# A Macaron block on eight cores: head 0 stacked by the engines, the second key stack copied by ScalarE, units moved within the heads' steps

## The chip, the cores and the metric

One Trainium2 chip, eight cores, one launch. The time is the device time of the slowest core, in microseconds.

## The reference, cut to what matters

`x` is 2 x 1024 x 128 (float32). `ffn` is a gated channel mix of one step back in time, `LN` a layer norm without weights.

```python
x = x + 0.5 * ffn(LN(x))          # sigmoid(xr Wr) * (square(relu(xk Wk)) Wv)
x = x + attn(LN(x))               # 16 heads of 64, rotary, causal, softmax(q k / 8)
x = x + 0.5 * ffn(LN(x))
```

Queries and keys have a bias and a rotation: each pair of columns becomes `a cos - b sin`, `b cos + a sin`. The scores are large, so the kernel keeps them exact to nearly float32: it works with a rounded part ("head") and what is left ("rest") of each operand.

## The kernel before, in words

Four cores share one batch. Each core takes the queries of 8 pieces of 33 positions (`NQ` = 264 with one before each piece) and all 1024 keys of its batch. It runs the first FFN for all 1024 positions and 8 more, attention for its queries, and the last FFN for its queries.

**Front.** `statistics`, `normalize` (L601), `transpose_group` (L816) and the FFN go in three groups of tokens: 8, 512 and 512. `update_residual` (L640, L643) writes the FFN's result to `X`. GpSimd computes `rstd` (`norm_scale`, L386, L389), the changed value weights (L406 to L412) and the rests of the weights (`weight_rests`, L416). TensorE multiplies value by output weights for 16 heads (L872), ScalarE copies them to `VO` (L511). VectorE and GpSimd fill the first 32 rows of `KB` and `QB` (L626, L396).

**Units.** A unit is a quad of four heads (`g`) and one of three kinds (`u`): queries (264 columns), or keys 0 to 511 or 512 to 1023. TensorE fills a bank for each of two halves with three matmuls (`project`, L902); VectorE multiplies each bank with two tables (`products`, L681, four instructions a unit) into `rt[:, n % 2]`; GpSimd adds pairs (`rotate`, L441), ScalarE rounds the sums (`round_unit`, L534), GpSimd takes the rests (L445). One unit, `QUICK_UNIT`, is added and split by VectorE (`rotate_quickly`, L692, L696). Six units (`FIRST_UNITS`) come ahead of the heads; the other six stand in the heads' steps by `UNIT_AT`: at 1, 2, 3 and 5, 6, 7, in the order query, key, key.

**Stacks.** SP stacks the parts by transfers. `stack_queries` stores a quad's query parts to DRAM (L322) and loads them in three (L331 to L333). `stack_keys` moves each head's four parts to `KS` (L350) and its two heads once more to `KB` (L353), in rings of five heads.

**A head.** `first_scores` (L916, L927) multiply `KS` by `QS` in three parts, with the mask, and need `k_loaded` and `q_loaded`. ScalarE's `begin_max` (L543) copies the first block, VectorE's `maximum` (L710, seven instructions) goes on in `col_max`; `transpose_max` (L954), `reduce_max` (L715), `max_rows` (L960) and `shift_rows` (L727) put the negated maximum in `QB`. `second_scores` (L938) add the products of `KB` and `QB` to the same banks, then ScalarE takes `exponentials` (L552), TensorE `weigh_tokens` (L975), ScalarE copies (L559), TensorE `project_out` (L992) and VectorE `add_output` (L735, L742).

**The order.** Every engine works through its instructions in the order written out by hand; a wait holds all that stands behind it. Step h of TensorE is: second scores of h; a unit's first half; `weigh_tokens(h-1)` part 0; first scores of h+1, part 2; the unit's second half; part 1 of weighing; first scores of h+2, part 0; the maximum's transposes of h+1; part 2 of weighing; rows; first scores of h+2, part 1; output of h-2. VectorE's step is: output of h-3, products of half 0, last maximum of h+1, products of half 1, reduction of h+1, first maximum of h+2, shift, middle maxima of h+2. ScalarE's: exponentials of h, `begin_max(h + 2)`, rounding of the unit of step h-1, copy of the weighted tokens of h-1.

## Time and profile before

| | us |
|---|---|
| median of 3 runs | 184.25 (183.28 to 195.55) |
| profiled execution | 183.11 |
| its span, slowest core (3) | 181.2 |
| spans of the eight cores | 178.3 to 181.2 |

The profile is that of core 3. "Busy" counts an engine's own instructions; PEld is the load of weights beside the matmuls; "SPq" is the time in which SP issues a transfer. In a row of the order of time, the bracket at the end says how long the engine was idle and what ended that. The granted clock is a share of TensorE's 2.4 GHz.

### The profile page before, as it was taken

The numbers are of one execution on the slowest core, as the hardware profiler recorded it, in microseconds if no ns is written. First come the engines' busy times: TensorE is split into PE (matmuls) and PEld (weight loads), VectorE is DVE, ScalarE is ACT, GpSimd is POOL, SyncE is SP. The second block draws the span as 40 slices with busy tenths as digits, with TensorE's granted clock in tenths as the row PEclk, the third lists the DMA queues.
The fourth block names the chain that finished last, engine by engine and source line by source line (L and its number), as shares of the span: only waits on it lengthen the run. The fifth ranks groups of instructions, "written<-read, shape, count | busy, mean of one in ns | idle before, by whom it ended". The sixth has DMA issues, their size and how long they took to land.

```text
span 181.2 us, 2977 instructions; the slowest of 8 cores (178.3 to 181.2 us)
## 1 busy us (share of the span) xinstructions
PE 150.8 (83%) x984; PEld 131.1 (72%) x984; DVE 128.0 (71%) x347; ACT 61.9 (34%) x139; POOL 68.0 (38%) x82
## 2 busy tenths in 40 slices
PE   0269939959718578999999999999999999999891
PEld 0144629938506476987999999999999999998461
DVE  1978897676998586377796989896677766644432
ACT  3044320350331363321534433355334334334011
POOL 3640398323956908230848530848300000000100
PEclk9999995555895855599999999999999999999998
DMA  4999940000459996579978599976789600000001
GB/s 125 246 158 189 309 199 5 0 0 0 112 124 241 206 208 134 153 157 247 223 165 211 136 267 211 207 179 151 175 199 211 144 2 4 0 0 0 4 0 30
DMA packets 12834, 24.15 MB, mean 133 GB/s; under 512 B 2728, under 2 KB 8979, under 8 KB 12435
## 3 DMA queue, kind: packets, MB, share of 16 engines
q1 hardware_dynamic: 12819, 23.96, 56.1%
q8 instruction: 8, 0.13, 0.3%
q14 instruction: 7, 0.06, 0.1%
HBM read 8.93 MB, written 2.43 MB: 63 GB/s over the span
## 4 chain that ended last, share of the span: by engine, by line
PE 50%; SPq 15%; DMA 13%; DVE 9%; POOL 6%; issue 4%; ACT 1%; DVEq 0%
PE PS L975 18%; DMA bv<-in_bv 8%; PE PS L992 7%; SPq L350 6%; PE PS L938 6%; PE PS L916 6%; PE PS L902 4%; SPq L353 3%; DMA KS<-parts_k 3%; PE PS L954 2%; DVE rt L681 2%; DVE XN L601 2%; PE PS L822 2%; POOL parts_k L408 2%; DVE rt L692 2%
## 5 line engine op out<-in xcount | busy, mean ns | idle before, releaser
L975 PE MATMUL PS<-early,XN 128*128 128x264 f32 (+7 forms) x256 | 46.5, 317 | 0.0
L710 DVE TENSOR_TENSOR early<-PS,early 128x231 f32<-128x231 f32 (+6 forms) x112 | 32.8, 293 | 12.5 <-PE PS L927 7.8
L975 PEld LDWEIGHTS PS<-early,XN 128*128 128x128 f32 x256 | 38.2, 194 | 2.0
L441 POOL TENSOR_TENSOR rt<-rt 128x512 f32<-128x512 f32 (+1 forms) x22 | 23.3, 1081 | 21.1 <-DVE rt L681 21.1
L916 PE MATMUL PS<-QS,KS 128*128 128x264 f32 (+7 forms) x128 | 28.0, 324 | 0.4 <-DMA KS<-parts_k 0.4
L552 ACT ACTIVATE early<-PS 128x496 f32<-128x496 f32 (+1 forms) x48 | 21.0, 503 | 17.0 <-PE PS L938 17.0
L681 DVE SCALAR_TENSOR_TENSOR rt<-PS,b_all,rope_k 128x512 f32<-128x512 f32 x32 | 22.2, 743 | 2.0 <-PE PS L902 1.8
L916 PEld LDWEIGHTS PS<-QS,KS 128*128 128x128 f32 x128 | 21.6, 210 | 1.5 <-DMA KS<-parts_k 0.7
L902 PE MATMUL PS<-xs,ws 128*128 128x512 f32 x48 | 17.6, 507 | 5.1 <-DVE rt L681 5.1
L445 POOL TENSOR_TENSOR parts_k<-rt,parts_k 128x512 f32<-128x512 f32 x14 | 18.0, 1306 | 6.9 <-ACT parts_k L534 6.9
L543 ACT ACTIVATE early<-PS 128x264 f32<-128x264 f32 x16 | 6.3, 392 | 38.2 <-PE PS L927 38.2
L938 PE MATMUL PS<-QB,KB 96*128 96x264 f32 (+7 forms) x128 | 18.7, 291 | 0.2 <-DVE QB L727 0.2
L938 PEld LDWEIGHTS PS<-QB,KB 96*128 96x128 f32 x128 | 17.3, 208 | 0.4 <-issue 0.3
L902 PEld LDWEIGHTS PS<-xs,ws 128*128 128x128 f32 x48 | 11.0, 248 | 7.8 <-DVE rt L681 5.8
L460 POOL TENSOR_TENSOR var_eps<-mv,eps 88x3 f32<-88x3 f32 x1 | 0.2, 188 | 42.9 <-DVE mv L788 42.9
L715 DVE TENSOR_REDUCE neg_max<-PS 88x3 f32<-88x384 f32 x16 | 8.8, 552 | 8.9 <-PE PS L954 8.9
L992 PE MATMUL PS<-VO,Y 128*88 128x130 f32 x96 | 14.0, 282 | 0.8 <-ACT Y L559 0.5
L742 DVE SCALAR_TENSOR_TENSOR XQ<-PS,recip,XQ 88x128 f32<-88x128 f32 x48 | 13.8, 341 | 1.1 <-POOL XQ L456 0.5
L816 PE MATMUL PS<-ident,XN 128*128 128x128 f32 (+2 forms) x18 | 5.0, 418 | 10.0 <-DVE XN L601 10.0
L992 PEld LDWEIGHTS PS<-VO,Y 128*88 128x88 f32 x96 | 10.9, 158 | 1.2 <-issue 0.6
L534 ACT ACTIVATE parts_k<-rt 128x512 fp32r<-128x512 f32 x16 | 9.6, 628 | 6.2 <-POOL rt L441 4.0
L601 DVE TENSOR_SCALAR XN<-X,mv,rstd 128x128 f32<-128x128 f32 (+2 forms) x18 | 9.6, 685 | 2.9 <-POOL rstd L389 2.6
(103 smaller groups left out, 207.6 us busy)
## 6 DMA issues: line engine op xcount, KB each, us to landing
KS<-parts_k SPq DMA_DIRECT2D x64, 128.0 KB, 2.9
KB<-parts_k SPq DMA_DIRECT2D x32, 128.0 KB, 2.8
q_scratch<-parts_q SPq DMA_DIRECT2D x16, 132.0 KB, 2.4
QS<-q_scratch SPq DMA_DIRECT2D x8, 264.0 KB, 4.2
rope_k<-in_rope_k SPq DMA_DIRECT2D x1, 2048.0 KB, 18.4
QB<-q_scratch SPq DMA_DIRECT2D x4, 264.0 KB, 4.8
rt<-in_w SPq DMA_DIRECT2D x1, 1024.0 KB, 6.1
rope_q<-in_rope_q SPq DMA_DIRECT2D x1, 528.0 KB, 14.2
```

Source lines behind the costliest of these rows:

```text
L441: pool.tensor_tensor(place[:, 2 * half, :], place[:, 2 * half, :], place[:, 3 - 2 * half, :], ALU.add).then_inc(sums_ready, 1)
L445: pool.tensor_tensor(unit_parts(g, u, 2 + half), place[:, 2 * half, :], unit_parts(g, u, half), ALU.subtract).then_inc(part_rests_ready, 1)
L552: act.activation(PT[:, h % 2, PART_START[part]:PART_START[part] + n], PS[:, bank_of(h, part), 0:n], ACT.Exp).then_inc(exps_ready, 1)
L601: done = dve.tensor_scalar(target[rows, t, :], source[rows, t, :], mv[rows, t, 0:1], rstd[rows, t:t + 1], ALU.subtract, ALU.mult)
L681: dve.scalar_tensor_tensor(out=rt[:, n % 2, 2 * half + k, cols], in0=PS[:, fill_bank(fill), cols], scalar=b_all[:, g, what:what + 1], in1= ...
L710: dve.tensor_tensor(place, PS[:, bank_of(h, part), start:start + cols_of(b)], place, ALU.max).then_inc(max_steps, 1)
L742: dve.scalar_tensor_tensor(out=XQ[:, t, :], in0=bank[:, t, 0:E], scalar=recip[:, h % 2, t:t + 1], in1=XQ[:, t, :], op0=ALU.mult, op1=ALU.a ...
L902: done = pe.matmul(place, weights[:, a, :], tokens[:, b, :], start=(n == 0), stop=(n == 2))
L916: pe.matmul(bank[:, start:start + cols_of(b) + extra(b)], KS[:, slot, b * P:(b + 1) * P], QS[:, h % Q_RING, b * PITCH - extra(b):], start= ...
L938: done = pe.matmul(bank[:, start:start + cols_of(b) + extra(b)], KB[:, slot, b * P:(b + 1) * P], QB[:, h % Q_RING, b * PITCH - extra(b):], ...
L975: done = pe.matmul(PS[:, Y_BANK, b * PITCH:NQ], XN[:, b, :], PT[:, h % 2, col:col + cols_of(b)], start=(b == 0), stop=(b == PARTS[2][-1][0]))
L992: done = pe.matmul(PS[0:QT, out_bank(h), t * OUT_PITCH:(t + 1) * OUT_PITCH], Y[:, h % 2, t * QT:(t + 1) * QT], VO[:, h, :], start=True, st ...
```

## The change

It alters seven things. (1) The residual's product stays in PSUM, GpSimd's work on the value weights is cut in four and waits for normalizations, the weights are rounded later, the memsets of `QB` and `KB` go; the rows for the maximum are now rows 64 to 66 of `QB`, against a row of ones in `KB` that comes by one transfer. (2) The tables and weights are loaded in another order, the key table in two. (3) Four units come ahead of the heads: (0,0), the query unit (0,1), (0,2) and the query unit (1,1); `UNIT_Q` is now 1, key units are 0 and 2. The pairs of (0,1) and (0,2) are added by TensorE (`SUMMED_UNITS`), and split by VectorE out of PSUM. (4) Head 0's slots of `KS`, `QS` and `QB` are written by GpSimd, ScalarE and VectorE instead of transfers. (5) `KB` is copied from `KS` by ScalarE for each head. (6) The value products stand behind the first units and head 0's first scores; matmuls on a zero tile (`keep_busy`) stand among them. (7) Units stand at steps 0, 1, 2, 3, 4, 6, 7 and 8; in steps 0 to 4 both halves come right after the second scores, and heads 1 and 4 (`LATE_HEADS`) have their first scores, parts 0 and 1, in step 0 and step 3.

```diff
-AUX = 32
+AUX = DK
-UNIT_Q = 0
-FIRST_BANKS = (MAX_BANK, PROJ_BANK, Y_BANK)
-FIRST_UNITS = [(g, u) for g in range(2) for u in range(UNITS)]
-QUICK_UNIT = (0, 2)
-UNIT_AT = {QUAD * g - 7 + u: (g, u) for g in range(2, QUADS) for u in range(UNITS)}
+UNIT_Q = 1
+FIRST_BANKS = (MAX_BANK, PROJ_BANK, Y_BANK, MAX_BANK, PROJ_BANK, MAX_BANK, PROJ_BANK, Y_BANK)
+SEQUENCE = [(0, 0), (0, UNIT_Q), (0, 2)] + [(g, u) for g in range(1, QUADS) for u in (UNIT_Q, 0, 2)]
+FIRST_UNITS = SEQUENCE[:4]
+SUMMED_UNITS = [(0, UNIT_Q), (0, 2)]
+SUM_BANKS = ((0, 1), (3, 4))
+VO_BANKS = (3, 3, 4, 3)
+LATE_HEADS = (1, 4)
+EARLY_STEPS = 5
+UNIT_AT = dict(zip((0, 1, 2, 3, 4, 6, 7, 8), SEQUENCE[4:]))
...
@@ sync: stack_keys and the order
+                    if h == 1 and a == 0:
+                        sp.wait_ge(pe_heads_ready, 4)
+                    elif h == 1 and a == 2:
+                        sp.wait_ge(part_rests_ready, 2 * pool_units(0, 0))
+                        sp.wait_ge(pe_rests_ready, 3)
...
+                    elif h and h % QUAD == 0 and a == 0:
+                        sp.wait_ge(part_heads_ready, pool_heads(g, UNITS - 1, 1))
                     elif h % QUAD == 0 and a == 2:
                         sp.wait_ge(part_rests_ready, 2 * pool_units(g, UNITS - 1))
                     sp.dma_start(KS[HALF * a:HALF * (a + 1), slot, :].bitcast(F32),
                                  parts_k[rows, g % 2, a, :]).then_inc(k_loaded[slot], 16)
-                for a in range(2):
-                    sp.dma_start(KB[AUX + HALF * a:AUX + HALF * (a + 1), slot, :].bitcast(F32),
-                                 parts_k[rows, g % 2, a, :]).then_inc(kb_loaded[slot], 16)
...
+            keep_queries_tokens()
+            sp.wait_ge(pe_rests_ready, 2)
+            for h in range(1, QUAD):
+                store_query(0, h)
+            sp.wait_ge(q_stored, q_stores(1))
+            load_queries(0, 1)
@@ gpsimd
+            for g in range(QUADS):
+                weight_rests(g)
             norm_scale(1, 0, GROUP_TILES[0], rows_of(1, GROUP_TILES[0][0]))
             norm_scale(1, 1, GROUP_TILES[1], rows_of(1, GROUP_TILES[1][0]))
+            pool.wait_ge(normalized, 5)
+            pool.wait_ge(value_weights_loaded, 32)
+            pool.tensor_copy(wv_first[:, :], wv[:, :, 0]).then_inc(value_weights_ready, 1)
+            pool.wait_ge(value_weights_ready, 1)
+            value_weights(0)
+            value_weights(1)
             norm_scale(1, 2, GROUP_TILES[2], rows_of(1, GROUP_TILES[2][0]))
-            weight_rests(3)
+            pool.wait_ge(normalized, 6)
+            value_weights(2)
+            value_weights(3)
...
+                if (g, u) == (0, 0):
+                    pool.wait_ge(sums_ready, 2)
+                    for half in range(2):
+                        pool.wait_ge(part_heads_ready, pool_heads(g, u, half))
+                        pool.tensor_tensor(KS[DK + HALF * half:DK + HALF * (half + 1), 0, 0:CHUNK],
+                                           place[0:HALF, 2 * half, :], unit_parts(g, u, half)[0:HALF, :],
+                                           ALU.subtract).then_inc(first_key_rests, 1)
+                        pool.wait_ge(first_key_rests, half + 1)
+                    for half in range(2):
+                        pool.tensor_copy(KS[HALF * half:HALF * (half + 1), 0, 0:CHUNK],
+                                         unit_parts(g, u, half)[0:HALF, :]).then_inc(first_key_heads, 1)
...
@@ scalar
+            def copy_key_heads(h):
+                if h == 0:
+                    act.wait_ge(first_head_rounded, 6)
+                    act.wait_ge(first_key_heads, 2)
+                else:
+                    act.wait_ge(k_loaded[h % K_RING], k_loads(h))
+                if h >= K_RING:
+                    act.wait_ge(shifted, score_no(h - K_RING, 3))
+                act.activation(KB[0:DK, h % K_RING, :], KS[0:DK, h % K_RING, :], ACT.Copy).then_inc(kb_copied, 1)
...
+            copy_vo(0)
+            round_unit(0, 0)
+            round_summed(0)
+            act.wait_ge(part_rests_ready, 2)
+            act.wait_ge(first_head_rounded, 4)
+            round_summed(1)
             begin_max(0)
+            copy_vo(1)
+            copy_key_heads(0)
+            copy_vo(2)
+            copy_vo(3)
+            act.activation(warm[:, :], eps[0:1, 0:1], ACT.Exp)
             for h in range(H):
                 exponentials(h)
+                if h + 1 in LATE_HEADS:
+                    begin_max(h + 1)
+                if h + 1 < H:
+                    copy_key_heads(h + 1)
                 if h == 0:
                     round_unit(*FIRST_UNITS[-1])
+                if h in (1, 2):
+                    round_unit(*UNIT_AT[h - 1])
+                if h + 2 < H and h + 2 not in LATE_HEADS:
+                    begin_max(h + 2)
+                if h > 2 and h - 1 in UNIT_AT:
                     round_unit(*UNIT_AT[h - 1])
@@ vector
-                dve.tensor_tensor(X[rows, places, :], X[rows, places, :], XN[rows, places, :],
+                dve.tensor_tensor(X[rows, places, :], values, X[rows, places, :],
                                   ALU.add).then_inc(residual_updated, 1)
...
+            split_tokens(0)
+            split_tokens(1)
+            normalize(1, 2, *group(1, 2), X, XN)
+            products(0, 0, 0)
+            split_tokens(2)
+            products(0, 0, 1)
+            products(0, UNIT_Q, 0)
+            products(0, UNIT_Q, 1)
+            products(0, 2, 0)
+            split_summed(0)
+            products(0, 2, 1)
+            split_first_head(0)
+            split_first_head(1)
+            split_summed(1)
...
+                if h + 1 in LATE_HEADS:
+                    maximum(h + 1, 0)
+                    maximum(h + 1, 1)
                 if h in UNIT_AT:
                     products(*UNIT_AT[h], 0)
+                    if h < EARLY_STEPS:
+                        products(*UNIT_AT[h], 1)
                 if h + 1 < H:
                     maximum(h + 1, 2)
-                if h in UNIT_AT:
+                if h in UNIT_AT and h >= EARLY_STEPS:
                     products(*UNIT_AT[h], 1)
@@ tensor
+            transpose_group(1, 0)
+            transpose_group(1, 1)
+            keep_busy(9, 3)
+            project(0, 0, 0)
+            keep_busy(3, 3)
+            transpose_group(1, 2)
+            project(0, 0, 1)
+            keep_busy(4, 3)
+            project(0, UNIT_Q, 0)
+            project(0, UNIT_Q, 1)
+            value_products(0)
+            project(0, 2, 0)
+            begin_sums(0)
+            end_sums(0)
+            project(0, 2, 1)
+            begin_sums(1)
+            end_sums(1)
+            for half in range(2):
+                project(*FIRST_UNITS[-1], half)
+            keep_busy(4, 2)
...
             for part in range(3):
                 first_scores(0, part)
+            value_products(1)
+            value_products(2)
             transpose_max(0)
-            first_scores(1, 0)
+            value_products(3)
             max_rows(0)
-            first_scores(1, 1)
             for h in range(H):
                 second_scores(h)
+                if h + 1 in LATE_HEADS:
+                    first_scores(h + 1, 0)
+                    first_scores(h + 1, 1)
                 if h in UNIT_AT:
                     project(*UNIT_AT[h], 0, h)
+                if h < EARLY_STEPS:
+                    if h in UNIT_AT:
+                        project(*UNIT_AT[h], 1, h)
+                    first_scores(h + 1, 2)
```

## Rows read from the trace of the kernel before

**Rows 1.** The page: busy time of the engines, granted clock in 40 slices.

```profile
PE 150.8 (83%) x984; PEld 131.1 (72%) x984; DVE 128.0 (71%) x347; ACT 61.9 (34%) x139; POOL 68.0 (38%) x82
...
PEclk9999995555895855599999999999999999999998
```

**Rows 2.** Stretches: length, busy PE PEld DVE ACT POOL, PEclk, DMA share, GB/s.

```profile
65.75:71.67 5.92, 5.11 (x27) 4.43 (x26) 4.45 (x12) 3.13 (x6) 3.17 (x3) 0.50 0.83 180
71.67:80.49 8.82, 8.61 (x50) 8.03 (x49) 4.85 (x14) 2.26 (x5) 3.22 (x4) 0.67 0.53 134
80.49:88.20 7.71, 7.21 (x52) 6.47 (x53) 5.79 (x15) 2.64 (x7) 1.25 (x2) 1.00 1.07 236
88.20:95.23 7.03, 7.00 (x56) 6.47 (x54) 6.33 (x18) 3.04 (x7) 4.67 (x5) 1.00 0.80 183
95.23:100.87 5.64, 5.61 (x50) 5.36 (x49) 3.88 (x14) 3.00 (x7) 5.01 (x5) 1.00 0.67 167
100.87:107.22 6.35, 6.32 (x56) 6.07 (x55) 5.57 (x18) 2.08 (x5) 2.91 (x4) 1.00 0.93 224
...
50.60:55.00 4.40, 0.00 (x0) 0.00 (x0) 4.30 (x7) 1.26 (x2) 1.63 (x1) 0.84 0.68 144
```

**Rows 3.** Order of time and groups, the start: start us, us, instruction.

```profile
21.36 3.60 POOL L408 TENSOR_TENSOR parts_k<-parts_k,wv_first 64x2048 f32<-64x2048 f32 x1
21.38 4.13 DVE L643 TENSOR_TENSOR X<-X,XN 128x512 f32<-128x512 f32 x1
...
28.85 3.02 DVE L601 TENSOR_SCALAR XN<-X,mv,rstd 128x128 f32<-128x128 f32 x4 [0.92 <-POOL rstd L389]
...
32.51 0.69 DVE L643 TENSOR_TENSOR X<-X,XN 128x512 f32<-128x512 f32 x1
...
L601 DVE TENSOR_SCALAR XN<-X,mv,rstd x18: 307/342/2091, 5.7 to 37.6; 128x128 f32<-128x128 f32 x16, 40x128 f32<-40x128 f32 x1, 8x128 f32<-8x128 f32 x1
...
L872 PE MATMUL PS<-parts_k 64*128 64x128 f32 x32 | 7.2, 423 | 0.0
```

**Rows 4.** Order of time, the way to head 0's second scores.

```profile
59.16 0.75 PE L916 MATMUL PS<-QS,KS 128*128 128x264 f32 x2
...
60.56 2.41 DVE L710 TENSOR_TENSOR early<-PS,early 128x231 f32<-128x231 f32 x7 [2.15 <-ACT early L543]
...
65.78 1.90 PE L938 MATMUL PS<-QB,KB 96*128 96x264 f32 x8
```

**Rows 5.** Groups by shape: busy us, mean ns, idle before.

```profile
L681 DVE SCALAR_TENSOR_TENSOR rt<-PS,b_all,rope_k 128x512 f32<-128x512 f32 x32 | 22.2, 743 | 2.0 <-PE PS L902 1.8
...
L445 POOL TENSOR_TENSOR parts_k<-rt,parts_k 128x512 f32<-128x512 f32 x14 | 18.0, 1306 | 6.9 <-ACT parts_k L534 6.9
...
L534 ACT ACTIVATE parts_k<-rt 128x512 fp32r<-128x512 f32 x16 | 9.6, 628 | 6.2 <-POOL rt L441 4.0 <-DVE rt L692 2.2
...
L534 ACT ACTIVATE parts_q<-rt 128x264 fp32r<-128x264 f32 x8 | 3.2, 421 | 8.5 <-POOL rt L441 8.5
```

**Rows 6.** Order of time, heads 3 to 5's steps.

```profile
90.25 1.40 DVE L681 SCALAR_TENSOR_TENSOR rt<-PS,b_all,rope_k 128x512 f32<-128x512 f32 x2
...
91.57 0.73 DVE L710 TENSOR_TENSOR early<-PS,early 128x99 f32<-128x99 f32 x3
...
95.26 1.08 PE L938 MATMUL PS<-QB,KB 96*128 96x264 f32 x8
95.78 1.29 ACT L552 ACTIVATE early<-PS 128x496 f32<-128x496 f32 x3 [0.84 <-PE PS L938]
...
98.82 0.39 ACT L543 ACTIVATE early<-PS 128x264 f32<-128x264 f32 x1 [1.76 <-PE PS L927]
...
99.81 2.52 POOL L445 TENSOR_TENSOR parts_k<-rt,parts_k 128x512 f32<-128x512 f32 x2 [0.63 <-ACT parts_k L534]
```

**Rows 7.** Head 4's first scores, and all transfers of the key stack.

```profile
85.58 0.50 PE L916 MATMUL PS<-QS,KS 128*128 128x264 f32 x2 [0.44 <-DMA KS<-parts_k]
...
DMA to landing us min/median/max: 2.3/2.9/4.8
```

More of the change, by code:

```diff
@@ L99, in unit_no @@
 def unit_no(quad, unit):
-    return UNITS * quad + unit
+    return SEQUENCE.index((quad, unit))
 def pool_units(quad, unit):
-    return unit_no(quad, unit) + 1 - ((quad, unit) > QUICK_UNIT)
+    return sum(1 for x in SEQUENCE[:unit_no(quad, unit) + 1] if x not in SUMMED_UNITS)
 def macaron(nc, x_in, halo_in, w_in, b_in, wv_in, wo_in, bv_in, bo_in, rope_k_in, rope_q_in, wr_t, wk_t, wv_t, mu_in,
@@ L655, in _, with split_tokens @@
             update_residual(2)
-            normalize(1, 2, *group(1, 2), X, XN)
-            for g in range(3):
+            def split_tokens(g):
                 n = BLOCKS if g == 0 else CHUNK
@@ L675, in products @@
                     else:
-                        dve.wait_ge(part_rests_ready, 2 * pool_units(*before))
+                        dve.wait_ge(part_rests_ready, 2 * pool_units(*SEQUENCE[n - 2]))
                 dve.wait_ge(filled, fill + 1)
                 what = half if u == UNIT_Q else 2 + half
-                table = rope_q[:, :, :] if u == UNIT_Q else rope_k[:, :, (u - 1) * CHUNK:u * CHUNK]
-                for k in range(2):
-                    dve.scalar_tensor_tensor(out=rt[:, n % 2, 2 * half + k, cols], in0=PS[:, fill_bank(fill), cols],
+                table = rope_q[:, :, :] if u == UNIT_Q else rope_k[:, :, tokens_of(u)]
@@ L743, in add_output @@
                                              in1=XQ[:, t, :], op0=ALU.mult, op1=ALU.add).then_inc(outputs_added, 1)
-            dve.wait_ge(tables_loaded, 32)
-            dve.wait_ge(weight_rests_ready, QUADS)
-            for unit in FIRST_UNITS[:-1]:
-                for half in range(2):
-                    products(*unit, half)
-                if unit == QUICK_UNIT:
-                    rotate_quickly()
             dve.wait_ge(mask_loaded, 64)
@@ L771, in _ @@
                     reduce_max(h + 1)
-                if h + 2 < H:
+                if h + 2 < H and h + 2 not in LATE_HEADS:
                     maximum(h + 2, 0)
@@ L775, in _ @@
                     shift_rows(h + 1)
-                if h + 2 < H:
+                if h + 2 < H and h + 2 not in LATE_HEADS:
                     maximum(h + 2, 1)
@@ L994, in project_out, with value_products @@
                 done.then_inc(outputs_ready, 1)
-            for unit in FIRST_UNITS:
-                for half in range(2):
-                    project(*unit, half)
+            def value_products(g):
+                if g == 0:
+                    pe.wait_ge(value_weights_ready, 2 + QUADS)
+                    pe.wait_ge(output_weights_loaded, 16)
+                    pe.wait_ge(query_rests_ready, 3)
+                elif g == 1:
+                    pe.wait_ge(pe_rests_ready, 3)
+                elif g == 2:
+                    pe.wait_ge(pe_rests_ready, 4)
+                else:
+                    pe.wait_ge(vo_ready, 2)
+                for k in range(QUAD):
+                    h = QUAD * g + k
+                    done = pe.matmul(PS[:, VO_BANKS[g], k * E:(k + 1) * E], wv[:, h, :], wo[:, h, :],
+                                     start=True, stop=True)
+                done.then_inc(vo_summed, 1)
@@ L1027, in _ @@
                     max_rows(h + 1)
-                if h + 2 < H:
+                if h + 2 < H and h + 2 not in LATE_HEADS:
                     first_scores(h + 2, 1)
```

342 lines of the change are left out of this document (200 added, 142 removed).

## The prediction

> **What bounds the kernel now.** I read the page first, then the stretches between fixed points, then the order of time around the first head, then one whole step, and last the key transfers. The page gives two facts: TensorE is busy 83% of the span, and the granted clock is at the lower of its two levels only in the first 45% of it [rows 1]. From 88 us on TensorE is practically never idle: 7.00 of 7.03, 5.61 of 5.64 and 6.32 of 6.35 us [rows 2]. The second scores of heads 0 to 6 begin at 65.78, 71.67, 80.49, 88.20, 95.23, 100.87 and 107.22; a step without a unit takes 5.64 us, with a query unit 6.35, with a key unit 7.03 (bounds and lengths of the stretches in [rows 2]). So there are two ways to a shorter span: start head 0 earlier, or take holes out of the five first steps. Ahead of head 0 the work is a chain over VectorE, GpSimd, ScalarE and transfers: 50.6 to 55.0 us has no matmul at all [rows 2], and the first scores begin only at 59.16 [rows 4].
>
> I fix points: T0 is the start of second_scores(0), now 65.8, and T5 that of head 5, now 100.9. After T5 both kernels have the same TensorE work: one query unit, two key units, eleven heads, the tail. Today T5 to the end is 181.2 - 100.9 = 80.3 us.
>
> **Part 1: the way to head 0.** Removed: (a) the addition of the residual, 128x512 with both operands in SBUF, which took 4.13 us beside GpSimd's 3.60 us subtraction and 0.69 us where GpSimd was free [rows 3]; with the product in PSUM and GpSimd's work cut in four I take 0.70, saving 3.4. (b) Normalizations beside GpSimd: 3.02 us for the four of one group [rows 3]; the new GpSimd waits for `normalized`, so I take four times the median of all, 4 x 0.342 = 1.4 [rows 3], saving 1.6 (the longest, 2.09, is the one that was held). (c) The two memsets (VectorE's 4.33 us lies beside other work; I take 0, at most its own length). (d) The value products, 7.2 us of TensorE [rows 3], move behind: one group stands among the first units, three after the first scores of head 0. (e) Four stores, three loads and six stacking transfers of head 0 become engine work.
> At the first of these the Trainium skill bears, page "SBUF — State Buffer", section "Who interferes with whom": a VectorE instruction with two SBUF inputs and a GpSimd instruction that reads SBUF exclude each other for a whole instruction. By that rule it would be 0.7 as soon as one operand is in PSUM; by the mean of the two rows 2.4, and the sum would be 1.7 worse.
>
> Now I follow the new order. The residual of group 1 is updated at 21 instead of 25.5; keys, gates and values of group 2 follow it (23.3 to 24.4 on TensorE, before 27.3 to 29.4), GpSimd's scale for group 1 at 24.1 after the four weight rests, normalization to 25.4, the update and statistics of group 2 to 28.0, scale 29.3, normalization 30.5. Then VectorE: two products of (0,0) 1.4 us [rows 5], the transposes and copies of group 2 beside them, split_tokens(2) to 33.6, two more products to 35.1. From here GpSimd is the longer chain: two sums of 1.27, two first-head rests of 32x512, which I take at the full 1.3 since the cost goes by columns, two copies of 0.6, two whole rests of 1.3 [rows 5]: 35.1 + 2.5 + 2.6 + 1.2 + 2.6 = 44.0. ScalarE waits for these before it may overwrite that place (`part_rests_ready, 2`), then rounds the summed key unit twice and copies head 0's rows twice, 4 x 0.63 = 2.5 [rows 5]: 46.5. VectorE (1.4 for each pair of products, splits 0.44 and 0.69) is ready by 46. So first_scores(0) begin at 46.5 instead of 59.16.
> From there to T0 took 6.6 us [rows 4]: 1.4 to the first maximum, 2.4 of maxima, 2.8 for transposes, reduction, rows, shift and what stood among them. Now three groups of value products stand between, 0.9 us each at the upper and 1.8 at the lower clock (the row's 7.2 us for four is at the lower) [rows 3]. At the upper clock they hide behind the maxima and T0 = 52.2; at the lower transposes wait for two of them, rows for the third, and T0 = 55.6. I take 53.0, nearer to the first, since fillers stand ahead. Gain 12.8.
>
> **Part 2: the first five steps.** They hold four key units and one query unit, before two and one (the first units are four instead of six), and two heads' first scores come late. Prices: two products 1.40, the last three maxima 0.73 [rows 6]; the four ahead of them 2.41 - 0.73, less a gap of 0.2, 1.5 [rows 4]; from the last maximum to the next second scores 2.0 (2.8 for head 0 with first scores at the lower clock among it [rows 4]), and 2.5 where an output projection stands there too (2.9 in the old step 3, 92.30 to 95.23, where TensorE was full [rows 2, 6]).
> Step 0: the first scores of head 1 begin after second_scores(0); ScalarE's exponentials come before its begin_max, which ends at 2.9; four maxima to 4.4, four products to 7.2, last maxima to 7.95, then 2.0. VectorE sets this, so the clock matters little: 10.0 to 10.8, taken 10.2.
> Step 1 is TensorE's: 6.8 at the upper clock; wholly at the lower (1.2 GHz) up to 12.2, since the eight matmuls of second scores took 1.90 there and 1.08 at the upper [rows 4, 6]. The old step 1 had a mean clock of 0.67 in 8.82 us, so 5.8 us at 0.50 and the rest at 1.00 [rows 2]; a little better than that is taken, 8.3, since its projections are dense.
> Steps 2 and 3: the keys of head 4. From T2: exponentials to 1.85 (second scores at 95.23, first exponential 95.78, 1.29 long [rows 6]), the new copy of the second key stack 64x1024, which no row shows. ScalarE needs 0.42 for 264 columns and 0.63 for 512 [rows 5], so 1.05 for 1024 (bounds 0.63 and 1.26). Then unit (1,2) is rounded 2.9 to 4.05, GpSimd's rests end at 6.0 to 6.1, the last transfer is issued at 6.65 and lands 2.5 later (rows: 2.3 to 4.8, median 2.9, with second-stack transfers in the queue [rows 7]): 9.15. Step 2 itself needs 5.5, so TensorE waits about 2.7 in step 3, before `first_scores(4, 0)`. From there VectorE is the chain: begin_max done at 1.0, four maxima 1.5, four products 2.8, last maxima 0.75, then 2.5: 8.55. T2 to T4 is 17.7; now these two steps cost 7.71 + 7.03 = 14.7.
> Step 4: both halves' products ahead of the last maximum put it 1.4 later than in the old step (its end was 92.30, 4.1 after the start [rows 2, 6]), and half of that was slack: 7.7 instead of 7.03.
> Sum: T5 = 53.0 + 10.2 + 8.3 + 17.7 + 7.7 = 96.9. Before: 100.9. Of 12.8 us gained, 8.8 are paid back.
>
> **Part 3: later key units.** Units (2,2) and (3,2) stand one step later than before, though heads 8 and 12 are due where they were. The old step 4 shows the chain from its start at 95.23: rounding behind begin_max (98.82), GpSimd's rests from 99.81 to 102.33 [rows 6], which is +7.1; issue of the two last parts +7.7, landing 2.5, so +10.2. A head's first scores stand 3.0 after a step's start (begin_max at 98.82 waited for them, 3.6 after 95.23, and they and the mask take 0.6 [rows 6]), 0.7 more where a query unit is in the step (6.35 - 5.64): head 8's are due at 5.64 + 3.7 = 9.3, head 12's at 5.64 + 3.0 = 8.6. Waits 0.9 + 1.6 = 2.5 us on TensorE, which has no slack there. The copies of the key stack by ScalarE, 16 x 1.05, cost nothing: in a step without a unit ScalarE waited 1.76 for begin_max [rows 6]; without that cover 0.3 a step, 5 in all at most. The 32 transfers removed sit on no path from T5 on.
>
> **Sum.** 181.2 - (100.9 - 96.9) + 2.5 = 179.7 of span. The profiled execution took 183.1, 1.9 more than its span, so 181.6. That execution lies 1.1 under the median of the three runs shown; I leave the forecast on the profiled one's footing. What a measurement here tells from no change is about 2%.
>
> **The rivals.**
> A, the head start stays. The keys of head 4 and of 8 and 12 are in time, steps go at TensorE's or VectorE's rate: T0 52.2, steps 10.0, 6.8, 5.5, 9.45, 7.7, so T5 = 91.7, end 172.0, time 173.9. For it: the queue carries a third fewer stacking transfers, and waits shrink wherever the step before is longer. Against it: the rounding can't come before begin_max and the key copy in ScalarE's order, whatever the transfers do. Between A and the forecast lie all mixtures.
> B, slower: the wait for head 4's keys lowers the clock. An idle stretch of 50.6 to 55.0 ended with the clock at 0.5, while a wait of 0.44 at 85.1 left it at 1.00 [rows 2, 7]. The hole of about 2.7 us and the thin step after it lie between. If it falls there, steps 3 and 4 are TensorE's at 12.5 each, about 5 more after the wait; with T0 at 55.6 the time is 181.6 + 2.6 + 5 = 189. It decides if this hole does what the one of 4.40 us did, and not what the one of 0.44 did.
> The Trainium skill, "TensorE: Matmul & The Clock Gate", section "HAM oscillation — how this bites in real kernels", says the same mechanism in general: a long enough wait makes the next stretch start cold. The trace agrees at 50.6 to 55.0.
> C, the start isn't much earlier: the GpSimd chain of eight instructions on the way to head 0 (9 us) or ScalarE's order behind it comes 5 us later than I put it, T0 at 58: 186.6.
>
> **Chances.** Forecast 0.42 (own range 179 to 186), A and its mixtures 0.35, B 0.15, C 0.08. The range 174.5 to 188 leaves out less than half of A's lower side and of B's upper. Faster by over 2% (under 179.6): A's 0.33 and 0.05 of the forecast, 0.38. Slower: 0.19, from B and C. Within 2%: 0.43.
>
> **What would show it.** Right: second_scores(0) near 53; a wait on KS of about 3 us ahead of head 4's first scores; steps 0 and 3 near 10 us or more with VectorE as releaser; waits on KS for heads 8 and 12; the residual addition at 0.7. Wrong: head 4's keys without a wait (then A), a granted clock of 0.5 after 75 us (then B), first scores of head 0 after 50 (then C).

## The result and the profile after

The changed kernel takes 192.33 us (median of 5 runs, 191.30 to 192.81), the kernel before 185.18 in the same session: a ratio of 1.0456 with the interval 1.0408 to 1.0503, so 4.6% slower. Forecast was 181.6, with 174.5 to 188. The profiled execution took 191.3, its slowest core (core 3) spans 189.5; before it was 183.1 and 181.2. In some executions the cores of one die run slower together; the ratios leave such executions out, as do the times given for the last experiment, where three of six are like that.

The page after, busy time and granted clock, against [rows 1]:

```profile
PE 162.2 (86%) x1020; PEld 136.4 (72%) x1020; DVE 116.0 (61%) x350; ACT 78.8 (42%) x162; POOL 67.6 (36%) x85
...
PEclk9999999999555859996999999999975699999998
```

TensorE is busy 11.4 us longer, with 36 matmuls more. These are 20 matmuls on the zero tile (39 take 9.4 us, 19 took 4.4 before) and the 16 that add the pairs of two units (5.8 us), so most of the 11.4 is added work. The row of the clock shows two shifts that go against each other: the stretch at the lower level ahead of head 0 (slices 6 to 9 before, counted from 0) is gone, and a new one stands late, in slices 29 to 31, where the kernel before had nines.

The stretches between the starts of second scores, core 3, against [rows 2] (length, busy PE, PEld, DVE, ACT, POOL, PEclk, DMA share, GB/s). They are steps 0 to 4, then step 10, step 11, and the tail from head 12 on:

```profile
54.66:65.08 10.42, 8.33 (x40) 7.16 (x40) 7.68 (x19) 4.80 (x10) 5.39 (x6) 0.66 0.22 54
65.08:74.89 9.81, 9.57 (x47) 8.48 (x48) 5.58 (x14) 4.25 (x8) 4.96 (x4) 0.67 0.38 83
74.89:80.92 6.03, 5.96 (x45) 5.39 (x46) 4.13 (x12) 3.65 (x7) 2.71 (x3) 1.00 0.18 38
80.92:93.78 12.86, 9.75 (x64) 8.67 (x63) 7.39 (x19) 4.03 (x9) 2.74 (x5) 0.87 0.67 147
93.78:101.46 7.68, 7.37 (x56) 6.47 (x55) 6.53 (x17) 4.04 (x8) 3.93 (x4) 1.00 0.62 148
133.83:142.97 9.14, 7.17 (x50) 6.79 (x49) 4.49 (x15) 3.00 (x6) 1.44 (x2) 0.83 0.74 164
142.97:152.03 9.06, 9.03 (x49) 8.48 (x48) 3.39 (x12) 3.21 (x6) 0.00 (x0) 0.60 0.31 69
152.03:189.50 37.47, 32.64 (x238) 27.65 (x236) 18.49 (x66) 13.43 (x27) 1.05 (x2) 0.98 0.02 5
```

Read as a ledger against the kernel before: T0 is 54.66 instead of 65.8, 11.1 us gained. The five first steps take 46.8 instead of 35.1 (65.8 to 100.9 [rows 2]), so T5 is 101.46 instead of 100.87: the head start is given back in full. From T5 to head 10 both kernels differ by 0.7 us more. Then steps 10 and 11 take 18.2 where they took 11.25, 7.0 us more, and that is nearly the whole of the difference of 8.3 between the spans. The two steps in the kernel before:

```profile
132.53:138.15 5.62, 5.59 (x50) 5.34 (x49) 3.87 (x14) 2.08 (x5) 0.00 (x0) 1.00 0.91 203
138.15:143.78 5.63, 5.60 (x50) 5.35 (x49) 3.88 (x14) 2.08 (x5) 0.00 (x0) 1.00 0.78 176
```

What TensorE waited for, in total, times, longest (the view of waits, core 3):

```profile
PE PS L1046 <- DMA KS<-parts_k: 5.4, 3, 3.0
PE PS L1046 <- ACT KS L613: 2.5, 1, 2.5
PE PS L1086 <- DVE early L843: 1.5, 2, 1.2
```

The first row is three waits for a key stack in KS: 3.01 us for head 4, 0.47 for head 8, 1.97 for head 12. All eight cores have these three, 4.7 to 5.9 us in sum. The second is the wait for head 0's rounded stacks, at 46.16.

The order of time around the update of the residual, head 0, head 4 and head 12:

```profile
17.31 4.96 POOL L458 TENSOR_TENSOR ws<-rt,ws 128x512 fp32r<-128x512 f32 x4 [7.32 <-ACT ws L572]
...
21.20 0.69 DVE L749 TENSOR_TENSOR X<-PS,X 128x512 f32<-128x512 f32 x1
...
46.16 0.46 PE L1046 MATMUL PS<-QS,KS 128*128 128x264 f32 x2 [2.46 <-ACT KS L613]
...
47.46 3.56 PE L1142 MATMUL PS<-parts_k 64*128 64x128 f32 x16
...
54.66 1.89 PE L1070 MATMUL PS<-QB,KB 67*128 67x264 f32 x8 [0.61 <-DVE QB L858]
...
76.56 1.05 ACT L625 ACTIVATE KB<-KS 64x1024 fp32r<-64x1024 f32 x1
77.51 1.14 ACT L596 ACTIVATE parts_k<-rt 128x512 fp32r<-128x512 f32 x2
...
78.21 2.49 POOL L516 TENSOR_TENSOR parts_k<-rt,parts_k 128x512 f32<-128x512 f32 x2 [4.37 <-ACT parts_k L596]
...
85.00 0.56 PE L1046 MATMUL PS<-QS,KS 128*128 128x264 f32 x2 [3.01 <-DMA KS<-parts_k]
...
86.17 1.56 DVE L843 TENSOR_TENSOR early<-PS,early 128x231 f32<-128x231 f32 x4 [3.90 <-ACT early L637]
...
132.05 1.15 ACT L596 ACTIVATE parts_k<-rt 128x512 fp32r<-128x512 f32 x2
...
132.76 2.51 POOL L516 TENSOR_TENSOR parts_k<-rt,parts_k 128x512 f32<-128x512 f32 x2 [0.65 <-ACT parts_k L596]
...
139.04 0.50 PE L1046 MATMUL PS<-QS,KS 128*128 128x264 f32 x2 [1.97 <-DMA KS<-parts_k]
```

Behind the last of these rows the clock falls. Core 3 and core 4 from 142 to 150, one stretch of the same program on two cores:

```profile
142.00:150.00 8.00, 8.00 (x35) 7.58 (x35) 2.65 (x10) 2.77 (x5) 0.00 (x0) 0.50 0.46 101
...
142.00:150.00 8.00, 7.97 (x67) 7.65 (x66) 5.85 (x21) 4.44 (x10) 0.00 (x0) 1.00 0.58 127
```

In these 8 us, both full, core 3 makes 35 matmuls at 1.2 GHz and core 4, the only one whose clock stayed at 2.4 GHz, makes 67. Core 4 has the shortest span, 185.4 against up to 189.5. Its own wait for head 12's keys was not shorter but the longest of the eight:

```profile
139.78 0.49 PE L1046 MATMUL PS<-QS,KS 128*128 128x264 f32 x2 [2.23 <-DMA KS<-parts_k]
```

The seven cores that fell had waited 1.40 to 1.97 us, and then ran at 1.2 GHz for some ten us (five cores) or some seven (cores 1 and 7).

### The profile page after: what moved, and what is told of

The parts are those of the page before. It is cut to its first block, busy times and chain, and to the rows that moved or that the text cites. A ratio compares the mean times of both kernels' runs of the same rounds, so it can differ in the third digit from the quotient of the medians.

```text
span 189.5 us, 3066 instructions; the slowest of 8 cores (185.4 to 189.5 us)
## 1 busy us (share of the span) xinstructions
PE 162.2 (86%) x1020; PEld 136.4 (72%) x1020; DVE 116.0 (61%) x350; ACT 78.8 (42%) x162; POOL 67.6 (36%) x85
## 4 chain that ended last, share of the span: by engine, by line
PE 59%; DVE 13%; POOL 11%; DMA 7%; ACT 4%; issue 3%; SPq 1%; DVEq 0%; POOLq 0%; ACTq 0%
PE PS L1107 16%; PE PS L1070 7%; PE PS L1046 7%; PE PS L1125 6%; POOL parts_k L516 5%; PE PS L1027 5%; DMA KS<-parts_k 4%; DVE rt L794 4%; PE PS L1086 3%; PE PS L1142 3%; DMA X<-in_x 2%; POOL rstd L443 2%; PE PS L949 2%; DVE XN L708 2%; PE PS L1092 2%
## 5 line engine op out<-in xcount | busy, mean ns | idle before, releaser
L1107 PE MATMUL PS<-early,XN 128*128 128x264 f32 (+7 forms) x256 | 48.2, 328 | 0.0
L1107 PEld LDWEIGHTS PS<-early,XN 128*128 128x128 f32 x256 | 39.9, 202 | 1.9
L500 POOL TENSOR_TENSOR rt<-rt 128x512 f32<-128x512 f32 (+1 forms) x18 | 19.4, 1098 | 16.6 <-DVE rt L794 16.6
L794 DVE SCALAR_TENSOR_TENSOR rt<-PS,b_all,rope_k 128x512 f32<-128x512 f32 x28 | 19.3, 745 | 4.3 <-PE PS L1027 4.3
L516 POOL TENSOR_TENSOR parts_k<-rt,parts_k 128x512 f32<-128x512 f32 x12 | 15.1, 1274 | 17.1 <-ACT parts_k L596 17.1
L1070 PE MATMUL PS<-QB,KB 67*128 67x264 f32 (+7 forms) x128 | 19.6, 300 | 1.0 <-DVE QB L858 1.0
L1070 PEld LDWEIGHTS PS<-QB,KB 67*128 67x128 f32 x128 | 18.2, 217 | 1.5 <-issue 1.4
L625 ACT ACTIVATE KB<-KS 64x1024 fp32r<-64x1024 f32 x16 | 16.8, 1049 | 0.0
L943 PE MATMUL PS<-ident,XN 128*128 128x128 f32 (+2 forms) x18 | 4.1, 350 | 10.0 <-DVE XN L708 9.9
L1057 PE MATMUL PS<-mask_bf,ident_bf 128*128 128x66 bf16 (+3 forms) x80 | 11.2, 208 | 0.0
## 6 DMA issues: line engine op xcount, KB each, us to landing
rt<-in_w SPq DMA_DIRECT2D x1, 1024.0 KB, 11.4
rope_q<-in_rope_q SPq DMA_DIRECT2D x1, 528.0 KB, 13.6
```

Of the source, the lines that this page charges most:

```text
L500: pool.tensor_tensor(place[:, 2 * half, :], place[:, 2 * half, :], place[:, 3 - 2 * half, :], ALU.add).then_inc(sums_ready, 1)
L516: pool.tensor_tensor(unit_parts(g, u, 2 + half), place[:, 2 * half, :], unit_parts(g, u, half), ALU.subtract).then_inc(part_rests_ready, 1)
L625: act.activation(KB[0:DK, h % K_RING, :], KS[0:DK, h % K_RING, :], ACT.Copy).then_inc(kb_copied, 1)
L794: dve.scalar_tensor_tensor(out=products_place(n)[:, 2 * half + k, cols], in0=PS[:, fill_bank(fill), cols], scalar=b_all[:, g, what:what + ...
L1070: done = pe.matmul(bank[:, start:start + cols_of(b) + extra(b)], KB[:, slot, b * P:(b + 1) * P], QB[:, h % Q_RING, b * PITCH - extra(b):], ...
L1107: done = pe.matmul(PS[:, Y_BANK, b * PITCH:NQ], XN[:, b, :], PT[:, h % 2, col:col + cols_of(b)], start=(b == 0), stop=(b == PARTS[2][-1][0]))
```

## The experiments

All ran after the prediction. Every edit is against the changed kernel unless something else is said. The fillers are matmuls on a tile of zeros, their result is never read.

**1. The last three units one step earlier.** Quad 3's units stand in steps 5 to 7 again, so head 12's keys are started a step earlier; step 5 gets a query unit and is 0.7 us longer, which covers the short wait for head 8.

```
-UNIT_AT = dict(zip((0, 1, 2, 3, 4, 6, 7, 8), SEQUENCE[4:]))
+UNIT_AT = dict(zip((0, 1, 2, 3, 4, 5, 6, 7), SEQUENCE[4:]))
```

> The changed kernel with quad 3's three units in steps 5, 6, 7 instead of 6, 7, 8 (as the kernel before has them); nothing else. Theory 1 (head 12's keys come late; the 1.97 us wait and the clock at its lower level for ten microseconds behind it cost some 7 us): the wait on KS ahead of head 12 goes, the granted clock stays at 1.00 from 90 us on, and the time falls by 6 to 7.5 us, to a ratio of 1.005 to 1.015 against the kernel before. Rival (the late steps are longer for another cause, such as ScalarE's copy of the second key stack): the time falls by under 2 us and steps 10 and 11 stay near 9 us.

Measured: 184.87 us, ratio 1.0063 (1.0030 to 1.0097). The only wait for a transferred key stack that is left is head 4's (3.24 in the core profiled), and behind it no core falls to the lower clock before the end of the attention. Steps 10 and 11:

```profile
128.45:134.07 5.62, 5.59 (x50) 5.34 (x49) 3.89 (x13) 2.99 (x6) 1.43 (x2) 1.00 0.78 170
134.07:139.70 5.63, 5.60 (x51) 5.34 (x49) 3.90 (x13) 2.99 (x6) 0.00 (x0) 1.00 0.84 189
```

So the place of three units is worth 7.2 us by the two ratios, and 7.0 of it lie in steps 10 and 11, with head 12's keys, whose wait is only 2 us long.

**2. The wait stays, TensorE works through it.** Nine fillers ahead of head 12's first scores.

```
+                if h == 10:
+                    pe.wait_ge(outputs_added, QTILES * (h - 2))
+                    keep_busy(9, PROJ_BANK)
```

> The changed kernel with nine matmuls of 512 columns on the zero tile (about 2 us) written ahead of head 12's first scores, in the bank of the projections; units stay where they are. It keeps the wait for the keys (nearly 2 us) and takes away only TensorE's idleness in it. Theory 1 with its split (wait 2.0, clock 5.0): the clock stays at 1.00, steps 10 and 11 together take 13.2 instead of 18.2 us, ratio near 1.02. Rival (the clock falls for another reason than the idle time, for instance the load of all cores): the clock falls all the same and the ratio stays near 1.045.

Measured: 187.82, ratio 1.0196 (1.0108 to 1.0284). TensorE's order of time there:

```profile
138.93 2.10 PE L949 MATMUL PS<-filler 128*128 128x512 bf16 x9
141.15 0.49 PE L1046 MATMUL PS<-QS,KS 128*128 128x264 f32 x2
```

Steps 10 and 11 as one stretch:

```profile
135.85:149.43 13.58, 13.40 (x106) 11.54 (x105) 7.79 (x26) 5.99 (x12) 1.43 (x2) 1.00 0.70 156
```

The keys come as late as before, but the clock stays at 1.00, on all eight cores, and the two steps take 13.6 instead of 18.2: 2.3 over the 11.25 without a wait. That splits the 7.0: some 2 are the wait, 4.6 to 5.0 the lower clock behind it.

**3. The same delay in the kernel before**, whose quad 3 is moved from steps 5 to 7 to steps 6 to 8 (diff against the kernel before).

```
-UNIT_AT = {QUAD * g - 7 + u: (g, u) for g in range(2, QUADS) for u in range(UNITS)}
+UNIT_AT = {QUAD * g - 7 + u + (g == 3): (g, u) for g in range(2, QUADS) for u in range(UNITS)}
```

> The kernel BEFORE with quad 3's three units one step later (6, 7, 8 instead of 5, 6, 7); nothing else. Theory 1: head 12's keys come late here too, by 2 to 3 us, the clock falls behind the wait, and the time rises by 5 to 8 us, ratio 1.03 to 1.045. Rival (the late keys come from the new order of ScalarE or SP, not from the step of the unit): no wait of over 0.5 us for head 12 and a ratio under 1.01.

Measured: 187.39, ratio 1.0102 (0.9933 to 1.0271), inconclusive as a time. In the profile head 12's first scores wait, between the two expectations, and behind this wait the clock stays up on all eight cores, whose waits are 1.14 to 1.20. The order of time, and then one core's stretch behind the wait:

```profile
141.07 0.50 PE L916 MATMUL PS<-QS,KS 128*128 128x264 f32 x2 [1.18 <-DMA KS<-parts_k]
```

```profile
139.00:150.00 11.00, 10.94 (x95) 10.44 (x94) 7.53 (x26) 4.14 (x10) 0.00 (x0) 1.00 0.78 170
```

Both expectations missed. The wait is there (1.2, not 2 to 3), and a hole of 1.2 us made its step 1.4 us longer, little more than itself.

**4. TensorE kept busy ahead of head 0.** `keep_busy(4, 2)` before `first_scores(0)` becomes `keep_busy(12, 2)`.

> The changed kernel with twelve instead of four matmuls on the zero tile ahead of head 0's first scores, where TensorE was idle for 2.5 us. Theory (the value products behind these scores run at the lower clock because of that hole, and so hold the maximum's transposes and rows): clock 1.00 until 51, value products 0.9 instead of 1.8 us a group, second scores of head 0 at 52 to 53 instead of 54.7, and the time 1.5 to 2 us lower, more if step 1 then starts at the upper clock. Rival (the clock falls there anyway, or VectorE's maxima end last): second scores of head 0 within 0.5 us of 54.7.

Measured: 186.65, ratio 1.0146 (1.0043 to 1.0250), more than expected. TensorE on its slowest core, 2:

```profile
46.63 2.05 PE L1142 MATMUL PS<-parts_k 64*128 64x128 f32 x16
48.86 0.53 PE L1086 MATMUL PS<-ident,early 128*88 128x128 f32 x3 [0.18 <-DVE early L843]
...
51.26 0.95 PE L1070 MATMUL PS<-QB,KB 67*128 67x264 f32 x7 [0.61 <-DVE QB L858]
```

Sixteen value products take 2.05 instead of 3.56, and T0 is 51.26 instead of 54.66; step 1 is still at the lower clock. The rest of the gain lies behind head 12's wait. The eight cores wait as long for its keys as in the changed kernel (1.50 to 2.25), yet only core 2 fell, after 1.86 (clock 0.66 in 137 to 147), and four cores with longer waits (1.91, 2.12, 2.20 and 2.25) did not. Why one core and not seven, these runs don't show.

**5. Head 4's keys: the unit rounded before the key stack is copied.** In step 2 ScalarE's `round_unit` goes ahead of `copy_key_heads(3)`.

```
+                if h == 2:
+                    round_unit(*UNIT_AT[h - 1])
                 if h + 1 < H:
...
-                if h in (1, 2):
+                if h == 1:
                     round_unit(*UNIT_AT[h - 1])
```

> The changed kernel with one swap: in step 2 ScalarE rounds unit (1,2) before it copies head 3's key stack (1.05 us). Theory (the copy stands on the chain to head 4's keys): the wait ahead of head 4's first scores falls from 3.0 to about 2.0 us, and the time by 1 us plus or minus what the clock does behind head 12's wait. Rival (GpSimd's sums end later than the copy): the wait stays at 3.0.

Measured: 189.71, ratio 1.0294 (1.0212 to 1.0375). Its order of time in step 2, which starts at 75.17:

```profile
76.83 1.16 ACT L596 ACTIVATE parts_k<-rt 128x512 fp32r<-128x512 f32 x2
77.55 2.50 POOL L516 TENSOR_TENSOR parts_k<-rt,parts_k 128x512 f32<-128x512 f32 x2 [3.73 <-ACT parts_k L596]
77.87 1.05 ACT L625 ACTIVATE KB<-KS 64x1024 fp32r<-64x1024 f32 x1
...
83.04 0.49 PE L1048 MATMUL PS<-QS,KS 128*128 128x264 f32 x2 [0.78 <-DMA KS<-parts_k]
```

Rounding starts 1.66 behind the step's start instead of 2.62, and the wait is 0.78, not the 2.0 expected: the stack landed 7.9 behind T2 instead of 10.1, so 2.2 us are won for a copy of 1.05. The last of the four transfers for head 4 shows the rest: in the changed kernel it is issued 6.4 us behind T2, here 5.5. Its time to landing, first in the changed kernel, then here:

```profile
DMA to landing us min/median/max: 3.7/3.7/3.7
...
DMA to landing us min/median/max: 2.4/2.4/2.4
```

That is so on all eight cores of both (3.4 to 4.1 against 2.3 to 2.4). With the new order the transfers for head 5, issued from 6.7 on, are the slow ones (3.2 to 3.8). So 0.9 us came from the order on ScalarE and 1.3 from issuing the last transfer ahead of a stretch in which transfers take longer; what slows them there is open. Step 3 goes from 12.9 to 10.1. Behind head 12's wait (1.38 to 2.00) two of the eight cores fell to the lower clock.

**6. Head 4's wait filled**: 14 fillers in step 3 ahead of `first_scores(4, 0)`.

> The changed kernel with fourteen matmuls on the zero tile (3 us) in step 3 ahead of head 4's first scores, in the bank of the maximum; the wait for the keys stays. Theory (the dip of the clock to 0.50 for some 3 us in step 3 costs 1.3 us): granted clock 1.00 through step 3, which takes 11.6 instead of 12.9 us. Rival (VectorE sets step 3 and the dip is hidden under it): step 3 stays at 12.9 within 0.4 us.

Measured: 191.70, ratio 1.0394 (1.0338 to 1.0450). Steps 3, and 10 with 11:

```profile
81.47:94.33 12.86, 11.13 (x77) 8.64 (x77) 7.29 (x19) 4.02 (x9) 3.79 (x5) 1.00 0.69 151
...
134.33:152.43 18.10, 16.13 (x98) 15.17 (x96) 7.88 (x26) 6.18 (x12) 1.43 (x2) 0.72 0.54 117
```

Step 3 is at 1.00 now and still takes 12.86, as at a mean of 0.87. The dip behind head 4's keys costs nothing, because VectorE's chain sets what follows (in the changed kernel it waited 3.90 for the same keys). That holds for a dip of some 3 us, as seven cores of the changed kernel have it (step 3 in 12.3 to 13.4 us, here 12.7 to 13.1 on the eight); on its core 4, where the dip lasted some 7, step 3 took 14.41. At head 12, where TensorE is full, the lower clock makes the hole cost three and a half times its length; here six of eight cores fell behind that wait, after 1.48 to 1.97 us, and two did not, after 1.49 and 1.52.

**7. The second key stack by two transfers a head** instead of ScalarE's copy, on top of experiment 1:

```
+                for a in range(2):
+                    sp.dma_start(KB[HALF * a:HALF * (a + 1), slot, :].bitcast(F32),
+                                 parts_k[rows, g % 2, a, :]).then_inc(kb_loaded[slot], 16)
...
-                if h + 1 < H:
-                    copy_key_heads(h + 1)
```

> The variant with quad 3's units in steps 5, 6, 7 (e1), and the second key stack of heads 1 to 15 brought by two transfers of 128 KB a head again instead of ScalarE's copy of 1.05 us. It tells whether this part of the change costs or brings anything. Theory 1 (the copies are hidden except on the chain to head 4's keys): against e1_units567 the time falls by 0 to 1 us, wait for head 4 about 2.2 us, since the queue is fuller. Rival (fewer transfers matter): waits on KS for other heads appear and the time rises by more than 1 us.

Measured: ratio 0.9924 (0.9888 to 0.9960), 1.4% under experiment 1, more than expected. Head 4's wait is 0.7 instead of 3.2, but on the profiled core waits of 0.7 for head 5 and 1.84 for head 12 come up, and the clock falls behind the last; the other seven cores wait at most 1.20 and 1.16 for these heads and stay at 2.4 GHz. On these seven some 3 us are won ahead of T5, and up to 1.5 lost behind it. The chain to head 4's keys is shorter for the same reason as in experiment 5: with no copy ahead of the rounding its last transfer is issued 5.5 us behind T2 and takes 2.3 to 2.4.

**8. Experiments 1, 4 and 5 together**, and nine fillers in step 3.

> Four edits to the changed kernel together: quad 3's units in steps 5, 6, 7; twelve matmuls on the zero tile ahead of head 0's first scores; in step 2 ScalarE rounds unit (1,2) before it copies head 3's key stack; nine matmuls on the zero tile in step 3 ahead of head 4's first scores. Theory: the gains add, since each takes away another hole (7.4 us from the first as measured, 3 from the second, 1 from the order, 1.3 from the clock in step 3): second scores of head 5 near 95.5, span near 177, ratio 0.97 to 0.98, faster than both. Rival (a saving ahead of the keys of head 8 only lengthens the wait there): wait for head 8 above 1.5 us and ratio above 0.985.

Measured: 178.83, ratio 0.9703 (0.9647 to 0.9759). No core waits for a transferred key stack; the nine fillers cover head 4's. T0 is 52.91, and T5 97.41 on the slowest core, 94.8 to 96.6 on the others, where 95.5 was expected. The fillers in step 3 are more than the shorter wait needs: step 3 takes 11.0 on all eight cores, against 10.1 in experiment 5 without them.

**9. The combination with step 0 filled**: fourteen fillers before head 1's transposes.

> e5_combo and fourteen more matmuls on the zero tile (3 us) in step 0 ahead of the transposes of head 1's maximum, where TensorE waited 3.75 us for VectorE. Theory (that hole sends step 1 to the lower clock, which costs it some 2.5 us of its 9.6): step 1 at 1.00 and 7 us long, second scores of head 2 near 70, ratio 0.955 to 0.965. Rival (VectorE or the keys set step 1 too, or the rests of the unit for head 4 then come late by as much): step 1 shrinks by under 1 us, or a wait on KS takes its place, ratio within 0.005 of e5_combo's 0.970.

Measured: 178.29, ratio 0.9654 (0.9569 to 0.9739). Steps 1 and 2 on the slowest core, 5:

```profile
62.00:69.41 7.41, 6.68 (x48) 5.97 (x48) 5.58 (x14) 4.03 (x8) 4.09 (x4) 1.00 0.51 109
69.41:78.40 8.99, 8.99 (x45) 8.36 (x46) 4.13 (x12) 3.64 (x7) 4.75 (x5) 0.62 0.44 98
```

Step 1 takes 7.4 at 1.00 instead of 9.6, and here the lower clock comes in step 2 instead (9.0 for 6.0). Cores 1, 5 and 7 span 177.0 to 177.5, the five others 173.3 to 174.1. The slowest core is the time. On five cores the theory holds, and for the time the ratio can't be told from the combination's.

**10. The combination with the two halves of the first units apart**, as the kernel before has them: `EARLY_STEPS = 5` becomes 0.

> e5_combo with the two halves of the units of steps 0 to 4 spread as in the kernel before (one half ahead of the last maximum, one behind), so this part of the change alone undone. Theory (both halves early put the maximum of the next head 1.4 us later and cost about 0.7 in each of steps 1 and 4, but bring the keys of head 4 earlier): step 4 at 7.0 instead of 7.7, the chain to head 4's keys about 1 us longer, time within 1 us of e5_combo. Rival (the early halves pay): time 2 us or more above e5_combo.

Measured: 176.52, ratio 0.9588 (0.9549 to 0.9626), the fastest version, by the ratios 2.1 us under the combination where at most 1 was expected. Its steps 0 to 4:

```profile
52.04:61.20 9.16, 5.82 (x39) 4.90 (x40) 7.37 (x18) 4.62 (x10) 4.25 (x6) 0.83 0.44 104
61.20:71.28 10.08, 9.84 (x51) 8.70 (x48) 5.89 (x14) 4.24 (x8) 5.16 (x5) 0.65 0.36 80
71.28:77.07 5.79, 5.76 (x46) 5.43 (x46) 4.22 (x12) 3.65 (x7) 4.39 (x5) 1.00 0.21 45
77.07:87.37 10.30, 9.68 (x74) 8.15 (x72) 7.20 (x19) 3.97 (x9) 2.40 (x4) 1.00 0.81 181
87.37:94.39 7.02, 6.99 (x56) 6.47 (x55) 6.48 (x17) 3.92 (x8) 3.13 (x3) 1.00 0.63 153
```

In the combination these steps took 10.2, 9.6, 6.0, 11.0 and 7.7. Step 1 is 0.5 longer. Steps 0, 3 and 4, which VectorE sets, are shorter by 1.1, 0.7 and 0.7: as I read it (no run separates it), with all four products ahead of the last maximum the next head's shift waits for two products more than it has to.

**11. Head 4 on time**: the combination with `LATE_HEADS = (1,)` and without the nine fillers.

> e5_combo without the delay of head 4: its first scores, parts 0 and 1, stand in step 2 again (and the nine matmuls on the zero tile, which belonged to the wait in step 3, go); head 1 stays late. Theory (the keys come when they come, 8 to 9 us after the start of step 2, so the wait moves into step 2 and holds the weighing and the maximum of head 3 as well): steps 2 and 3 together 18.5 to 19 instead of 17.0 us, ratio 0.975 to 0.985, if the clock does not fall; with it up to 0.995. Rival (VectorE's longer step 3 is the dearer of the two): steps 2 and 3 together under 17 us and a ratio below 0.970.

Measured: 184.53, ratio 1.0012 (0.9980 to 1.0044). Both expectations missed: it is 3.2% over the combination. Head 4's first scores in step 2, and then the stretches of steps 2 and 3:

```profile
78.51 0.78 PE L1048 MATMUL PS<-QS,KS 128*128 128x264 f32 x2 [3.92 <-DMA KS<-parts_k]
```

```profile
70.62:83.16 12.54, 8.62 (x53) 8.16 (x54) 5.38 (x16) 4.03 (x8) 3.89 (x4) 0.76 0.59 128
83.16:93.75 10.59, 10.56 (x55) 9.50 (x54) 6.03 (x16) 3.77 (x8) 1.29 (x2) 0.64 0.22 49
```

The two steps take 23.1 us, in the combination 17.1: the wait is 3.92, and behind it TensorE is full (10.56 of 10.59) at a clock of 0.64. Holding head 4 back is the cheaper way to wait for its keys, and not for the fillers' sake: in experiment 5, which has none in step 3, the two steps take 16.1 at a clock of 1.00.

**12. The fastest version with ten fillers in step 0**, where TensorE stood idle for 2.43 us.

> The version with the halves of the early units spread out again, plus ten matmuls on the tile of zeros in step 0 (nothing of the output changes), in the place where TensorE stood idle for 2.43 us before head 1's transposes; without them step 1 took 10.1 us at a mean granted clock of 0.65. Theory (a drop of the clock follows an idle stretch and costs what the matmuls behind it lose): the drop behind step 0 is gone, step 1 takes 7 to 8 us, ratio 0.945 to 0.955. Rival (the drop is only postponed, as it was to step 2 on three of eight cores in the version with fourteen such matmuls): the slowest core keeps a slow step later on, ratio 0.955 to 0.965, no better than without the ten.

Measured: 176.93 to 177.14 in three executions, the kernel before 182.70 to 184.27 beside them, so about 0.965 and no better than without. On three of eight cores step 1 now takes 6.7 at 2.4 GHz, at the cost of a step 0 of up to 11.2 on two of them; the other five still show 0.57 to 0.79 in 60 to 68, and four of these a step 1 of 9.97 (9.3 to 10.1 without the fillers). The rival holds for the time: the slowest core keeps its slow step, in the same place as before.

## Why the prediction was wrong, by its own steps

The forecast's span was 179.7, measured 189.5. 4.6 of the 9.8 lie ahead of T5, 5.2 behind it.

- **Part 3 failed, with the largest single miss.** It found both waits, 0.9 and 1.6, measured 0.47 and 1.97: 2.4 for 2.5, a sum nearer than its parts. But it priced them at their length alone, and wrote "TensorE has no slack there". Without slack every us at the lower clock is lost as well. Behind head 12's keys the clock was 0.50 for ten microseconds, 4.6 to 5.0 us more (experiments 1 and 2). The mechanism is rival B's, which I had placed at head 4 alone, by the length of the hole. I had not asked it of head 12's. This miss alone didn't turn the sign: with it taken away (experiment 2) the ratio is still 1.0196, and with the 4.6 us ahead of T5 taken away the span would be 184.9, over the old 181.2.
- **Rival B at its own place** was half right: the clock does fall behind head 4's keys, but in step 3 it costs nothing (experiment 6), against the 5 us of the rival. That its total of 189 lies near the measured 191.3 is luck, as its 5 us were lost at another head. Rivals A and C are out: all three waits came, and head 0's first scores began at 46.16.
- **Part 1** held in its mechanism: first scores of head 0 at 46.16, forecast 46.5; the residual addition 0.69 with one operand in PSUM, forecast 0.70 (4.13 before [rows 3]). The Trainium skill, "SBUF — State Buffer", section "Who interferes with whom", has that rule, and this case's 0.69 agrees, as against the 2.4 of the mean of rows: GpSimd's own subtractions with SBUF operands ran beside it (17.31 to 22.27). Mis-sized is the last piece: T0 was taken as 53.0, "nearer to the first" of its two ends since fillers stand ahead. The wait of 2.46 at 46.16 came behind those fillers, value products took 3.56 for two groups, and T0 was 54.66, near the lower-clock end of 55.6. With more fillers it is 51.3 (experiment 4), under the upper-clock 52.2. This piece was 1.7 us too low.
- **Part 2**: step 0 10.4 for 10.2, and VectorE sets it. Step 1 9.8 for 8.3: the forecast's own sum is wrong here. 8.3 is 1.5 over the 6.8 at the upper clock, which leaves 3.0 us at the lower one, not "a little better" than the old step's 5.8; with 5.8 it would have been 9.7. Measured were a mean clock of 0.67 and so 6.5 us at the lower. T2 to T4 18.9 for 17.7: the order exponentials, key copy, rounding, rests was right (the copy is 1.05 as reckoned), and the last transfer was issued at T2 + 6.4, forecast 6.65. Mis-sized is its way: 3.7 instead of 2.5, so the keys landed at T2 + 10.1, not + 9.15, a wait of 3.0 for 2.7. Step 4 7.68 for 7.7. Together 2.9 us.
- **The copies by ScalarE cost nothing from T5 on**, as forecast: 16.8 us of ScalarE in all, no wait of second scores for them in the view of waits, and in experiment 1 the eight cores need 80.2 to 80.4 us from T5 to the end, where the kernel before needed 80.2 to 80.4. Their one place on the path is the one in step 2 (experiment 5).

What stays open: why seven cores fell behind head 12's wait in the changed kernel, six in experiment 6, two in experiment 5 and one in experiment 4, at waits of the same lengths; and what slows the transfers that are issued from some 6.4 us behind T2 on.

## What to carry to other kernels

Price a wait on a full engine twice: by its length, and by what the work behind it takes at the lower clock if that engine is TensorE. Here 1.97 us of hole cost 7. Ask it of every hole of the changed order, the small late ones too, where what follows is dense. The length of a hole of 1.4 to 2.3 us didn't tell here whether the clock would fall, so both outcomes belong in the forecast, and on eight cores the one that falls sets the time. A unit of work moved one step later has to be held against the first head that reads it. And a head start is worth only what the following steps can hand on: 11.1 us were won ahead of head 0, and five steps gave them all back; fillers ahead of head 0, another order on ScalarE and VectorE in these steps and the last three units a step earlier brought the ratio to 0.9588.
